# Attention passes: VectorE's order within a slot, and the slots of mixing, normalisations and feed-forward

## The diff under test

VectorE's order within a slot goes from `invert, sum_a, max0, sum_b, max1, join` to `invert, max0, sum_a, max1, join, sum_b`. Of the items placed by slot, `per_layer` and `mask` come one slot earlier, `mix` and `turn_mix` one later, `stats 1` and `affine 1` one earlier, `turn_n2` one later, `hidden 1` into the slot of `hidden 0`, `norm 2` one, `affine 2` two and `turn_n3` one slot later. No instruction is added, removed or resized.

```diff
@@ -83,9 +83,9 @@
             if q == 0:
-                place(at - 8, "per_layer", l, q, 0)
+                place(at - 9, "per_layer", l, q, 0)
             place(at - 6, "project", l, q, 0)
-            place(at - 5, "mask", l, q, 0)
+            place(at - 6, "mask", l, q, 0)
@@ -96,11 +96,11 @@
-            for slot, kind, part in ((12, "mix", 0), (14, "turn_mix", 0), (16, "attend", 0), (16, "stats", 0),
-                                     (16, "rstd", 0), (17, "norm", 0), (18, "affine", 0), (20, "stats", 1),
-                                     (20, "rstd", 1), (22, "norm", 1), (23, "affine", 1), (25, "turn_n2", 0),
-                                     (27, "hidden", 0), (28, "hidden", 1), (31, "mlp", 0), (31, "stats", 2),
-                                     (31, "rstd", 2), (33, "norm", 2), (35, "affine", 2), (37, "turn_n3", 0)):
+            for slot, kind, part in ((13, "mix", 0), (15, "turn_mix", 0), (16, "attend", 0), (16, "stats", 0),
+                                     (16, "rstd", 0), (17, "norm", 0), (18, "affine", 0), (19, "stats", 1),
+                                     (20, "rstd", 1), (22, "norm", 1), (22, "affine", 1), (26, "turn_n2", 0),
+                                     (27, "hidden", 0), (27, "hidden", 1), (31, "mlp", 0), (31, "stats", 2),
+                                     (31, "rstd", 2), (34, "norm", 2), (37, "affine", 2), (38, "turn_n3", 0)):
@@ -574,7 +574,7 @@
-                run(v, do, first=("invert", "sum_a", "max0", "sum_b", "max1", "join"))
+                run(v, do, first=("invert", "max0", "sum_a", "max1", "join", "sum_b"))
```

## The program it belongs to

```python
D, B, L, E, H, F = (6, 4, 256, 128, 16, 512)      # run with B = 8
rel = jnp.exp(-jnp.abs(pos[:, None] - pos[None, :]) / DECAY)
def layer(h, p):
    q = (h @ wq.T + bq_).reshape(bh, sl, H, DH)
    k = (h @ wk.T + bk_).reshape(bh, sl, H, DH)
    scores = jnp.einsum('blhd,bmhd->bhlm', q, k) * inv_sqrt_d
    w_avg = jax.nn.softmax(scores, axis=-1).mean(axis=1)
    new_w = jax.nn.softmax(CSCALE * w_avg + rel[None], axis=-1)
    sa = jnp.einsum('blm,bme->ble', new_w, h)
    h1 = _ln(h + sa, l1w, l1b)
    h2 = _ln(h1, l2w, l2b)
    ff = jax.nn.relu(h2 @ w1.T + b1_) @ w2.T + b2_
    return _ln(h2 + ff, l3w, l3b)
```

## Baseline

| | us |
|---|---|
| median of 3 runs | 2280.47 (2273.87 to 2296.33) |
| the profiled execution | 2278.32 |
| its span | 2276.4 |
| PE busy over the span | 1981.4 (87%) |
| VectorE (DVE) busy | 1714.8 (75%) |
| ScalarE (ACT) busy | 1647.2 (72%) |
| GpSimd (POOL) busy | 1263.4 (56%) |

### Its profile

The page is one execution under the profiler, slowest core; times in us unless marked ns, Lnnn a source line. Parts: engine busy times, 40 slices in busy tenths (PEclk is TensorE's granted clock), DMA queues, the critical chain, the costliest instruction groups (busy, mean ns, idle before and its releaser), DMA issues. The chain is left out here.

```text
span 2276.4 us, 40732 instructions
## 1 busy us (share of the span) xinstructions
PE 1981.4 (87%) x9638; PEld 1254.6 (55%) x9638; DVE 1714.8 (75%) x4069; ACT 1647.2 (72%) x5239; POOL 1263.4 (56%) x2137
## 2 busy tenths in 40 slices
PE   4899999999999999999997784949995888898886
PEld 2455555555555555555555463336652666666665
DVE  5999999899899989999995425068876666766673
ACT  3888888788888878888884231459962778787874
POOL 2566766676667667667666333048874434443440
PEclk9999999999999999999998797869996999999999
DMA  1000000000000000000000311102212000000000
GB/s 44 1 1 4 7 13 4 3 17 4 5 7 13 4 3 17 4 4 7 13 1 1 130 53 48 30 19 93 101 56 72 1 1 1 1 1 1 1 1 19
DMA packets 30509, 45.93 MB, mean 20 GB/s; under 512 B 9352, under 2 KB 21904, under 8 KB 29952
## 3 DMA queue, kind: packets, MB, share of 16 engines
q1 hardware_dynamic: 29008, 40.52, 5.6%
q0 software_dynamic: 1248, 2.59, 0.3%
HBM read 39.34 MB, written 5.32 MB: 20 GB/s over the span
## 5 line engine op out<-in xcount | busy, mean ns | idle before, releaser
L405 ACT ACTIVATE a_prob<-a_scores,a_negmax 128x256 f32<-128x256 f32 x1536 | 706.2, 479 | 122.0 <-DVE a_negmax L506 91.7
L506 DVE TENSOR_REDUCE a_negmax<-a_scores 128x2 f32<-128x512 f32 x768 | 525.5, 685 | 53.3 <-PE a_scores L628 44.8
L628 PE MATMUL a_scores<-a_km,a_qT 32*128 32x512 f32 x1536 | 436.3, 646 | 63.2 <-ACT a_prob L405 56.2
L639 PE MATMUL a_heads<-a_prob,a_diag 128*128 128x256 f32 x1536 | 391.3, 388 | 11.0 <-POOL a_diag L308 7.5
L308 POOL TENSOR_TENSOR a_diag<-ident,a_rowinv 128x256 f32<-128x256 f32 x384 | 240.9, 632 | 157.4 <-DVE a_rowinv L547 150.3
L405 ACT ACTIVATION_READ_ACCUMULATOR a_prob<-a_scores,a_negmax 128x1 f32 x1536 | 323.2, 210 | 0.0
L639 PEld LDWEIGHTS a_heads<-a_prob,a_diag 128*128 128x128 f32 x1536 | 280.5, 193 | 62.8 <-POOL a_diag L308 25.1
L628 PEld LDWEIGHTS a_scores<-a_km,a_qT 32*128 32x128 f32 x1536 | 117.3, 184 | 196.2 <-issue 98.3
L1374 DVE TENSOR_TENSOR_SCAN c_state<-c_decay,c_psD 128x1024 f32<-128x1024 f32 x64 | 146.1, 2286 | 34.2 <-PE c_psD L1477 23.3
L1238 POOL TENSOR_TENSOR c_du<-c_state,c_c_row 128x1024 f32<-128x1024 f32 x64 | 151.3, 2366 | 33.6 <-DVE c_state L1374 24.3
L486 DVE SCALAR_TENSOR_TENSOR a_sums<-a_prob,a_rowinv,a_sums 128x256 f32<-128x256 f32 x288 | 141.1, 490 | 29.0 <-DVE a_rowinv L547 2.0
(11 more groups left out here) (286 smaller groups left out, 4282.8 us busy)
## 6 DMA issues: line engine op xcount, KB each, us to landing
c_c_row<-c_rows SPq DMA_DIRECT2D x32, 512.0 KB, 3.6
a_w<-in_a_w SPq DMA_DIRECT2D x12, 256.0 KB, 2.6
b_w<-in_b_w SPq DMA_DIRECT2D x1, 2816.0 KB, 15.2
a_rows<-in_a_rows SPq DMA_DIRECT2D x12, 128.0 KB, 2.0
b_w<-in_b_w SPq DMA_DIRECT2D x1, 1536.0 KB, 18.2
d_wqkv<-in_d_wqkv SPq DMA_DIRECT2D x2, 768.0 KB, 5.7
b_rows_in<-in_b_blank SPq DMA_DIRECT2D x1, 1518.0 KB, 8.8
b_packed<-b_rows_in SPq DMA_DIRECT2D x5, 264.0 KB, 4.2
```

Of the source, the lines that this page charges most:

```text
L405: ins = a.activation(prob[part % RING][:, c, :], psS[part % 2][:, c, :], ACT.Exp, bias=negmax[part % 2][:, c:c + 1], accum_out=rowsum[part ...
L506: v.tensor_reduce(negmax[part % 2][:, hs], psS[part % 2][:, hs, :], AX.X, ALU.max, negate=True).then_inc(s["negmax_ready"], 1)
L628: p.matmul(psS[part % 2][:, h * BH:(h + 1) * BH, :], qT[u][rows, t * P:(t + 1) * P], km[u][rows, c:c + BH, :], start=True, stop=True)\
L639: ins = p.matmul(psH[:, t, :], diag[part % RING][:, h, :], prob[part % RING][:, h * BH + 1, :], start=(j == 0 and h == 0), stop=(j == HG - ...
```

## On the chip

Faster: a run takes 1.6% less time than it did.

| | before | after |
|---|---|---|
| median, us | 2279.86 (4 runs, 2273.87 to 2296.33) | 2246.95 (4 runs, 2236.31 to 2254.97) |
| ratio | | 0.9843, 95% interval 0.9808 to 0.9878 |
| span of the profiled execution | 2276.4 | 2234.3 |
| last instruction of stage A (L579) starts at | 1262.9 | 1223.3 |

The change gains 1.6%. Of the 42.1 us between the two spans 39.6 lie ahead of L579, so nearly all of it is in stage A. Of these, 29.5 us are won by the start of the last score pass (1211.0 before, 1181.5 after), and 10 more behind it, where stage A runs out (51.9 us from there to L579 before, 41.8 after); what shortens that end was not traced. These two executions stand further apart than the medians, which differ by 33 us.

A forecast was written before the change was run, and what follows sets the result against it. Only the first stage could move, bounded by a tight ring of TensorE, VectorE and ScalarE, with TensorE's idle time capping the gain near 57 us; 2280 - 28 (new order) + 2 (moved slots) = 2254 us, between 2222 and 2290.

The forecast's parts named there:

- three steps: First stage: a new order frees 4.8% of VectorE, half survives as 28 us gained, and moved slots lose 2 us.
- the ring: First stage's steady 960 us: TensorE 95% busy, VectorE 90%, ScalarE 83%, waiting on each other, none alone the limit.
- Half of VectorE's freed time survives: VectorE before sum_a, first stage: most of 4.8% idle time goes, half survives, 2.4% of 1150 us: 28 us gained.
- The slots moved are worth little by themselves: First stage's slots: norm 2 leaving norm 0 evens VectorE, set against joined hidden blocks and mix's turn; 2 us lost.
- Both hidden blocks in one slot: ScalarE, shared slot of the hidden blocks: four activations of 0.42 us on top of four exponentials.
- the strongest way to the other side: Where hidden blocks meet: 48 sequences lose 1.2 us each, 58 us lost against 28 won, 2310 us; slower by over 1%: 0.17.
- the cap on the gain: TensorE in the first stage's steady part: its idle time, 5% of 960 us, caps the gain near 57 us.

## Afterwards

### Why the prediction was right in the time and wrong in the reasons

The forecast was 2254 us, in a range of 2222 to 2290; 2247 was measured. The total is right, and by luck: of its three steps two missed. The new order was to gain 28 us and, with the slots as they were, gained nothing; the moved slots were to lose 2 us and carry the gain.

**The main cause.** The gain comes from the moved slots, through TensorE, the fullest engine of the ring (95% busy). A slot is one score pass and whatever is placed beside it. Where a slot gave TensorE little to do, it ran out of work and stood for ScalarE's exponentials. Before, that was twice a sequence, 0.66 and 0.39 us; ahead of the second stop ScalarE had the mix and a hidden block's activations in one slot. The moved slots took nearly all of this away: TensorE's idle time before the scores fell from 45.5 to 6.7 us in 960. Most of that was lost again at another place, the head sums, before which its idle time rose from 5.7 to 37.3 us, because GpSimd's mask came to run beside norm 2 (VectorE's subtraction and scaling of the third normalisation) and held it up; `join`, with which VectorE adds the head sums to its own, came later for it, and TensorE's next head sums wait for `join`. Per slot TensorE's idle time fell by 0.022 us, from 0.161 to 0.139, and its busy time by 0.045, from 2.935 to 2.890; with the two hidden blocks apart again it was 2.916, so 0.026 of that belong to their meeting, and the rest was not traced.

The stops by themselves are shown by a smaller change. Mix and its turn one slot later, together with the third norm's items (norm 2, affine 2 and its turn), put an item of TensorE into an empty slot and parted ScalarE's items. Those moves, with VectorE's new order, took 1.3% off (2248.75 us, ratio 0.987, 0.9835 to 0.9905). TensorE's busy time per slot stayed at 2.94 us and its idle time fell from 0.161 to 0.092 us. Neither half does it: with the new order, mix and its turn alone gave 0.9993, and the order by itself 1.0011. The third norm's items weren't tried alone, so which of them is needed is not shown beyond the timeline, in which its turn fills the empty slot.

| | old slots | new slots, mask where it was | new slots, mask beside norm 2 |
|---|---|---|---|
| old order on VectorE | 1 | 0.9843 | 1.0445 |
| new order on VectorE | 1.0011 | 0.9741 | 0.9843, the change |

**"Half of VectorE's freed time survives": wrong with the old slots.** The forecast said that a maximum between the reciprocal and its sum frees 4.8% of VectorE, and that half of that, 28 us, shows. The freeing was real: 40.5 us of idle time before the sums in 960 us went away. With the new order alone the kernel took 2285 us against 2283: the maxima then waited 104.2 us for scores instead of 28.9. The step that failed is the factor of one half. VectorE at 90% was not what the ring waited for; TensorE's stops before scores hardly moved (41.5 to 34.5 us), and new ones before head sums, for GpSimd's diagonal, came to them (3.2 to 18.5 us). Once the slots were evened and the mask was out of the way, the same order was worth 1.0 point of ratio (0.9843 to 0.9741), close to the forecast's 1.2%. So the mechanism exists, and needs the other change first. In the change as it was made the order was worth far more, 6 points (1.0445 to 0.9843), through something that the forecast didn't have: with it TensorE's stops for `join` beside a held norm 2 are 0.89 to 0.96 us instead of 1.4 to 2.0 (one excepted), and the granted clock over the 960 us is 1.00 instead of 0.89. That `join` now stands ahead of the second sum fits this; it wasn't tried by itself.

**"The slots moved are worth little by themselves": wrong, twice.** The forecast put them at 2 us of loss. Without the mask's move they are worth 1.6% of gain, with the old order (2242 us, ratio 0.9843). The mask's move, put on top of the other moves, costs 6 points under the old order (2388 us, 4.5% above the kernel before) and 1.0 point under the new one (2247 against 2221 us with the mask alone put back). The forecast read the move of norm 2 as relief for VectorE and didn't look at what GpSimd does in its new slot. There the mask, 1.89 us, ran beside it, and norm 2 rose from 345 to 1244 ns a piece, 71 us of VectorE in 960; with the mask put back it took 446. The Trainium skill, page "SBUF — State Buffer", section "Who interferes with whom", states that `tensor_scalar` can run in a mode that uses the port pair shared with GpSimd, and that the first to issue holds the pair for its whole instruction while the other fully blocks. The trace agrees: the two instructions of norm 2 together took 2.42 us, to the end of the mask.

**"Both hidden blocks in one slot": harmless.** The forecast feared four activations in a row, and made of it the strongest way to the other side (2310 us). With the blocks together the old slots under the new order took 2286 us against 2285, and with the blocks apart the kernel after took 2241 against 2247: no difference that shows, either way. The way in which it did get slow, with the old order, was another: a held norm 2, a late join, TensorE idle for 1.4 to 2.0 us, and behind 18 of 32 such stops its clock at the lower level.

**The rest.** TensorE's idle time as the cap on the gain was the right place to look, but not a cap on the whole: the best kernel here, at 2221 us, gained 61 us where the cap was near 57. In its steady slots the idle time fell from 0.161 to 0.097 us and the busy time from 2.935 to 2.893, which over 384 slots is 25 us and 16, and 10 us more came from the end of the stage, behind the last score pass; the cap counted neither of the last two. The sum over `rel` wasn't counted either: 723 ns beside GpSimd's diagonal, 482 once a maximum stood between, 19 us of VectorE in 960. The same section of the Trainium skill states that a VectorE instruction with two SBUF inputs contends with a GpSimd instruction that reads SBUF; the trace agrees, by these two numbers.

### What to carry to other kernels

In a ring of engines with fixed slots, add up each engine's work slot by slot, and look for slots in which the fullest engine has too little to do while another has too much; an average share finds neither, and a freed engine that isn't the fullest only waits elsewhere. Moves must be judged together: here one order was worth nothing with one table of slots, 1 point of ratio with another and 6 with a third. And before a VectorE instruction is moved, look at what GpSimd runs in the new slot.

### What the runs showed of the hardware that was not expected

- VectorE's `tensor_scalar` of 128x128 fp32 took 341 ns (median of 96) before and up to 1931 ns beside a GpSimd multiply of 1.89 us; the maxima (scores in, 679 to 685 ns) kept their duration in every kernel here.
- Stops of TensorE of 1.4 to 2.0 us, once in a sequence, were followed by its lower clock in some cases and not in others. In the kernel with the moved slots and the old order there were 32 in the 960 us, for `join`; behind 14 the head sums took 1.96 to 1.99 us, behind 18 they took 2.44 to 3.68. Behind one stop of 2.04 us (at 278 us) they took 1.99, behind one of 1.50 us (at 811 us) 2.75. Behind a stop of 1.76 us the granted clock was 0.50 from 224 to 232 us, and a score pass took 2.07 us instead of 1.13. The kernel after had 39 stops at this place, of 0.89 to 0.96 us and one of 1.54, and its head sums took 1.96 to 1.99 us behind all of them. Over the 960 us that was a clock of 0.89 against 1.00, from waits for `join` of 56.5 and 37.3 us.
- The kernel before had the lower clock too, for a few us at a time: 0.66 from 621 to 626 us, behind a stop of 1.86 us before the scores.
